# Gather both halves of a pair from one copy of K and V, with six gathered tiles, and start the raw attention earlier

**Trace summary.** One profiled execution on the slowest core, in us unless ns is written; L12 is line 12 of the kernel. 1 busy time (PEld: TensorE's weight loads), 2 busy tenths in 40 slices (PEclk: granted clock), 3 DMA queues, 4 the chain that ended last, 5 costly groups with the idle time before them and its releaser, 6 DMA issues.

```text
span 8496.3 us, 233835 instructions
## 1 busy us (share of the span) xinstructions
PE 7210.6 (85%) x77292; PEld 4687.4 (55%) x77292; DVE 5219.0 (61%) x12139; ACT 3672.4 (43%) x9783; POOL 3289.8 (39%) x9700
## 2 busy tenths in 40 slices
PE   8978899788997889978899788997889978899788
PEld 4555555555555555555555555556555555555555
DVE  4575655756557565575655756557565575655756
ACT  2245622556225562255522555225552255522555
POOL 1245522455224552245521455224552245522545
PEclk9998999889999899988999989998899988999889
DMA  3201132011320113211132111321113211122101
GB/s 101 67 17 28 41 89 67 19 27 41 88 67 19 27 47 81 67 24 23 51 77 67 24 23 53 74 67 25 22 53 74 67 26 21 58 70 67 28 19 58
DMA packets 304147, 416.41 MB, mean 49 GB/s; under 512 B 162769, under 2 KB 175249, under 8 KB 298577
## 3 DMA queue, kind: packets, MB, share of 16 engines
q1 hardware_dynamic: 302928, 401.11, 19.6%
HBM read 85.46 MB, written 67.63 MB: 18 GB/s over the span
## 4 chain that ended last, share of the span: by engine, by line
PE 58%; DVE 21%; ACT 9%; issue 7%; DMA 4%; DVEq 1%; ACTq 0%; POOL 0%; SPq 0%; POOLq 0%
PE PS L644 11%; PE PS L708 8%; PE PS L935 5%; ACT arena L1110 4%; DVE arena L1166 4%; DVE arena L1256 4%; PE PS L860 4%; PE PS L688 4%; PE PS L800 3%; ACT arena L1004 3%; PE PS L869 3%; PE PS L900 3%; PE PS L847 3%; PE PS L676 2%; DVE arena L1363 2%
## 5 line engine op out<-in xcount | busy, mean ns | idle before, releaser
L1004 ACT ACTIVATE arena<-PS 128x128 f32<-128x128 f32 (+4 forms) x4544 | 1671.5, 391 | 1915.0 <-PE PS L644 608.7
L575 POOL COPY arena<-arena 64x129 f32 x6144 | 1527.2, 292 | 1136.5 <-PE PS L906 1089.7
L1166 DVE COPY arena<-PS 64x256 f32<-64x256 f32 (+5 forms) x1656 | 762.9, 473 | 1060.7 <-PE PS L708 532.2
L1166 DVE COPY arena<-arena 64x129 f32 x4096 | 951.8, 293 | 506.0 <-PE PS L906 445.5
L644 PE MATMUL PS<-arena 64*64 64x256 f32 x18432 | 1040.1, 377 | 43.2 <-issue 29.0
L500 POOL TENSOR_TENSOR arena<-arena 128x384 f32<-128x384 f32 x384 | 331.9, 866 | 1638.5 <-PE PS L644 1630.1
L644 PEld LDWEIGHTS PS<-arena 64*64 64x64 f32 x18432 | 739.1, 132 | 368.0 <-issue 156.6
L1256 DVE RECIPROCAL arena<-arena 128x512 f32<-128x512 f32 x256 | 857.6, 3350 | 135.1 <-ACT arena L1052 135.1
L800 PE MATMUL PS<-W,BUF 128*128 128x192 f32 x4096 | 812.9, 346 | 27.2 <-ACT BUF L1032 20.5
L505 POOL TENSOR_TENSOR BUF<-BUF,arena 128x512 f32<-128x512 f32 x256 | 327.4, 1279 | 1296.9 <-ACT arena L1040 1296.9
L840 PE MATMUL PS<-arena 64*64 64x192 f32 x8192 | 674.2, 372 | 152.8 <-POOL arena L575 120.3
(11 more groups left out here) (102 smaller groups left out, 10417.7 us busy)
## 6 DMA issues: line engine op xcount, KB each, us to landing
arena<-arena SPq DMA_DIRECT2D x384, 289.0 KB, 4.5
arena<-arena SPq DMA_DIRECT2D x384, 256.0 KB, 4.6
BUF<-in_x SPq DMA_DIRECT2D x18, 2048.0 KB, 11.5
kv_rows<-arena SPq DMA_DIRECT2D x256, 130.0 KB, 3.2
arena<-kv_rows SPq DMA_DIRECT2D x256, 130.0 KB
arena<-arena SPq DMA_DIRECT2D x256, 128.0 KB, 2.3
out<-BUF SPq DMA_DIRECT2D x64, 512.0 KB, 2.6
arena<-in_taps SPq DMA_DIRECT2D x96, 112.0 KB, 2.8
```

The costliest lines, as they stand in the source:

```text
L575: last = pool.tensor_copy(G[p % GD][0:D, j // 3, j % 3, :], KVB[0:D, bass.ds(off, KVW)])
L1004: return nc.scalar.activation(o, i, ACT.Copy)
L1166: return nc.vector.tensor_copy(o, i)
```

**Old kernel.**

| | before |
|---|---|
| median of three runs | 8511.65 us (8501.63 to 8530.29) |
| the profiled execution's own time | 8498.16 us |
| its span | 8496.3 us |
| granted TensorE clock, mean | 0.928 of full speed |
| TensorE busy, matmul | 7210.6 us (85%) |
| VectorE busy | 5219.0 us (61%) |
| ScalarE busy | 3672.4 us (43%) |
| GpSimd busy | 3289.8 us (39%) |
| chain that ended last | TensorE 58%, VectorE 21%, ScalarE 9%, issue 7%, DMA 4% |

**Reference program.**

```python
# layer 0: multi-scale linear attention on the raw qkv and on a 5x5 depthwise + pointwise "agg" of it
ms = concat([qkv, agg]); q, k, v = split(ms); q, k = relu(q), relu(k)
kv  = einsum('bgnd,bgne->bgde', k, [v, 1])
out = einsum('bgnd,bgde->bgne', q, kv); out = out[..., :-1] / (out[..., -1:] + EPS)
x   = x + conv2d(out, w_proj)
# layer 1: 4 heads of 64; each of 64 query blocks attends to its T = 6 best key blocks ...
blk_scores = einsum('bhnd,bhmd->bhnm', mean(q blocks), mean(k blocks)); lut = top_k(blk_scores, T)
kg, vg = kr[lut], vr[lut]                       # gather of 6 blocks of 64 keys per query block
o_s = softmax(q @ kg.T * scale) @ vg
# ... and linear attention with softmax features over all other blocks
o_l = (c_q @ kv_q) / (c_q . ks_q + EPS) @ proj_lw.T + proj_lb
x = x + out_w @ (o_s + o_l)
```

**Modification.** The two partition halves of `G` are now both gathered from the lower partitions of `KVB`, so that the copies of K into the upper half, half of the copies of V, and the swapping of indices go. The offsets of two neighbouring pairs lie side by side in a row of 32, and GpSimd and ScalarE load those of two pairs at once; VectorE loads four for each pair, now behind the maxima. `G` has six tiles instead of four, in room won by a smaller dynamic DMA scratch. In layer 0 the raw attention stands behind the even pairs 8 to 22 instead of the odd pairs 11 to 23 and the end of the loop; the relu of its queries on GpSimd begins at pair 7 instead of 9. Each hunk is cut to the changed lines and a line around them.

```diff
@@ -42,7 +42,7 @@
 TURN_LAG = 7
-GD = 4
+GD = 6
 LEAD = 2
@@ -62,18 +62,18 @@
     g, m = n // 24, n % 24 - 8
-    return g * HALF_ITEMS + (I_CQ + 2 * (m + 8) if m < 0 else I_CKV + 2 * m + 2 * max(0, (m - 2) // 2))
+    return g * HALF_ITEMS + (I_CQ + 2 * (m + 8) if m < 0 else I_CKV + 2 * m + 2 * ((m + 1) // 2))
...
-    return I_CKV + min(4 * c + 8, 32) + 2 * c if src == 0 else I_LAST + max(2 * c, 4 * c - 4)
+    return I_CKV + 4 * c + 2 + 2 * c if src == 0 else I_LAST + max(2 * c, 4 * c - 4)
...
-    return 1 if any(i == g * HALF_ITEMS + att_item(0, c) + k for g in range(2) for c in range(NCH - 1)
+    return 1 if any(i == g * HALF_ITEMS + att_item(0, c) + k for g in range(2) for c in range(NCH)
                     for k in range(2)) else 0
@@ -132,7 +132,7 @@
         BUF = [sb(f"BUF{k}", [P, KT, L]) for k in range(2)]
-        ARENA = 31110
+        ARENA = 31110 + 2 * 6 * KVW
         arena = sb("arena", [P, ARENA])
@@ -285,8 +285,7 @@
         s_tbe = sem("qk_stored")
-        s_v2 = sem("v_in_both_halves")
-        s_kv2 = sem("kv_in_both_halves")
+        s_v2 = sem("odd_v_in_lower_half")
         s_kvd = sem("kv_of_blocks_stored")
@@ -320,9 +319,10 @@
-        def pair_offsets(hl, p):
-
-            return IDXR[:, hl * 8 * NBLK + 16 * p:hl * 8 * NBLK + 16 * p + 16]
+        def offsets_at(hl, p, at, n):
+
+            start = hl * 8 * NBLK + 32 * (p // 2) + at
+            return IDXR[:, start:start + n]
@@ -420,11 +420,11 @@
                             sp.wait_ge(s_o, hd * NP - NP)
-                        slots = IDXR[:, hl * 8 * NBLK:(hl + 1) * 8 * NBLK].rearrange("o (p s) -> o p s", s=16)
-                        for blk in range(2):
+                        slots = IDXR[:, hl * 8 * NBLK:(hl + 1) * 8 * NBLK].rearrange("o (p s) -> o p s", s=32)
+                        for blk in range(4):
                             for side in range(2):
-                                at, k = 8 * side + 3 * blk, 8 * h + 3 * side
-                                sp.dma_start(slots[:, :, at:at + 3], IDX[blk:blk + 63:2, k:k + 3]
+                                at, k = 12 * side + 3 * blk, 8 * h + 3 * side
+                                sp.dma_start(slots[:, :, at:at + 3], IDX[blk:blk + 61:4, k:k + 3]
                                              ).then_inc(s_ir[hl], 16)
@@ -464,7 +464,7 @@
             pool.wait_ge(s_bias, 2)
-            pool_regs = [pool.alloc_register(f"offset{j}") for j in range(6)]
+            pool_regs = [pool.alloc_register(f"offset{j}") for j in range(12)]
@@ -507,13 +507,13 @@
                             toeplitz(24 * g + m)
-                            if m == 9:
+                            if m == 7:
                                 for k in range(3):
...
                                 settle(pool)
-                            if m >= 9 and m % 2:
-                                chunk = chunk_of(RAW[0], (m - 9) // 2)
+                            if 7 <= m < 23 and m % 2:
+                                chunk = chunk_of(RAW[0], (m - 7) // 2)
                                 pool.tensor_scalar(chunk, chunk, 0.0, None, ALU.max).then_inc(s_qr, 1)
@@ -531,47 +531,33 @@
-                            def k_to_upper(p):
-                                pool.wait_ge(s_tbe, hd * TP + p + 1)
-                                settle(pool)
-                                for w in range(2):
-                                    last = pool.tensor_copy(twos[D:P, 2 * p:2 * p + 2, 1 - w, 0:D],
-                                                            twos[0:D, 2 * p:2 * p + 2, w, 0:D])
-                                last.then_inc(s_kv2, 1)
-
                             for p in range(TP):
...
                                 if p >= 1:
-                                    pool.wait_ge(s_v2, 2 * (hd * TP + p))
-                                if p >= 4:
-                                    pool.wait_ge(s_kv2, hd * TP + p - 3)
+                                    pool.wait_ge(s_v2, hd * TP + p)
                                 settle(pool)
...
                                 settle(pool)
-                                for side in range(2):
-                                    here, there = slice(D * side, D * (side + 1)), slice(D - D * side, P - D * side)
-                                    pool.tensor_copy(twos[there, 2 * p:2 * p + 2, 1, D:2 * D],
-                                                     twos[here, 2 * p:2 * p + 2, 0, D:2 * D]).then_inc(s_v2, 1)
-                                if p >= 3:
-                                    k_to_upper(p - 3)
-                            for p in range(TP - 3, TP):
-                                k_to_upper(p)
-
-                            pool.wait_ge(s_kv2, (hd + 1) * TP)
-                            pool.wait_ge(s_ir[hl], (b * 2 + hp + 1) * 64)
+                                pool.tensor_copy(twos[0:D, 2 * p:2 * p + 2, 1, D:2 * D],
+                                                 twos[D:P, 2 * p:2 * p + 2, 0, D:2 * D]).then_inc(s_v2, 1)
+
+                            pool.wait_ge(s_v2, (hd + 1) * TP)
+                            pool.wait_ge(s_tbe, (hd + 1) * TP)
+                            pool.wait_ge(s_ir[hl], (b * 2 + hp + 1) * 128)
                             settle(pool)
                             for p in range(NP):
-                                pool.load(pool_regs, pair_offsets(hl, p)[:, 0:6])
+                                if p % 2 == 0:
+                                    pool.load(pool_regs, offsets_at(hl, p, 0, 12))
                                 if p >= GD:
...
                                 for j in range(6):
-                                    off = pool.snap(pool_regs[j], min_val=0, max_val=LAST)
+                                    off = pool.snap(pool_regs[6 * (p % 2) + j], min_val=0, max_val=LAST)
                                     last = pool.tensor_copy(G[p % GD][0:D, j // 3, j % 3, :],
@@ -714,8 +700,7 @@
                         pe.wait_ge(s_w2, b * 4 + 2 * g + 1)
-                        conv(range(8, 24), lambda m: m >= 11 and m % 2 and attend_raw((m - 11) // 2))
-                        attend_raw(NCH - 1)
+                        conv(range(8, 24), lambda m: m % 2 or attend_raw((m - 8) // 2))
                         wait_stored(24 * g + 23)
@@ -952,8 +937,8 @@
                     op(OUTG[n % 3][e * D:(e + 1) * D, 256:512], PS[D:P, BANKS[i], 0:256]).then_inc(s_free[e], 1)
-                    if m >= 11 and m % 2:
-                        attend(0, (m - 11) // 2)
+                    if m >= 8 and m % 2 == 0:
+                        attend(0, (m - 8) // 2)
@@ -975,7 +960,6 @@
             conv(range(8, 24), copy)
-            attend(0, NCH - 1)
             for t in range(SUM_ITEMS[1]):
@@ -1011,7 +995,7 @@
             act.sem_inc(s_free[0], 2)
-            act_regs = [act.alloc_register(f"offset{k}") for k in range(2)]
+            act_regs = [act.alloc_register(f"offset{k}") for k in range(4)]
@@ -1093,14 +1077,15 @@
                             def load_offsets(p):
-                                act.load(act_regs, pair_offsets(hl, p)[:, 12:14])
+                                if p % 2 == 0:
+                                    act.load(act_regs, offsets_at(hl, p, 16, 4))
...
                                 for j in range(2):
-                                    off = act.snap(act_regs[j], min_val=0, max_val=LAST)
-                                    last = copy(G[p % GD][D:P, 1, 1 + j, :], KVB[D:P, bass.ds(off, KVW)])
+                                    off = act.snap(act_regs[2 * (p % 2) + j], min_val=0, max_val=LAST)
+                                    last = copy(G[p % GD][D:P, 1 - p % 2, 1 - p % 2 + j, :], KVB[0:D, bass.ds(off, KVW)])
                                 last.then_inc(s_ga, 1)
@@ -1129,8 +1114,9 @@
-                            act.wait_ge(s_kv2, (hd + 1) * TP)
-                            act.wait_ge(s_ir[hl], (b * 2 + hp + 1) * 64)
+                            act.wait_ge(s_v2, (hd + 1) * TP)
+                            act.wait_ge(s_tbe, (hd + 1) * TP)
+                            act.wait_ge(s_ir[hl], (b * 2 + hp + 1) * 128)
                             settle(act)
@@ -1173,7 +1159,7 @@
             MOMENTS = 6
-            DVE_N = 2 * MOMENTS + 4 + 4 * NCH + 3 + 8
+            DVE_N = 2 * MOMENTS + 4 + 4 * NCH + 3 + 7
             mv = MV.rearrange("p (k s) -> p k s", k=KT)
@@ -1312,9 +1298,7 @@
-                        upper = lambda tile: tile.rearrange("p (h k) -> p h k", h=NH)[:, :, 3:6]
                         order.after(copy(IDXF, IU))
-                        order.after(nc.vector.tensor_scalar(upper(IU), upper(IU), 1, None, ALU.bitwise_xor))
                         nc.vector.tensor_scalar(IDX, IU, float(KVW), None, ALU.mult).then_inc(s_idx, 1)
@@ -1386,14 +1370,15 @@
                             def load_offsets(p):
-                                dve.load(dve_regs, pair_offsets(hl, p)[:, 8:12])
```

(14 more changed lines are left out.)

**Effect.** Run time went down by 5.0%.

| | before | after |
|---|---|---|
| median | 8515.72 us (8501.63 to 8530.29) | 8089.42 us (8072.69 to 8094.25) |
| ratio, with its 95% interval | | 0.9496 (0.9474 to 0.9518) |
| the profiled execution's own time | 8498.16 us | 8072.69 us |
| its span | 8496.3 us | 8070.9 us |
| granted TensorE clock, mean | 0.928 | 0.930 |

The account below looks back on a forecast made before the run. The prediction took layer 1's attention steps, chained through VectorE's gathers and maxima and ScalarE's exponentials, to carry most of the gain. 160 us there, 64 in layer 0 and 32 in token steps made 256, so about 8255 us, range 8120 to 8430.

Parts of the forecast that it names:

- Six tiles: Layer 1 attention steps: gathers run directly behind the maxima, next maxima start when scores end; 5 us per head, 160 us.
- The offset loads are rearranged at about equal sum: Offset loads of the engines: their rearrangement was taken to leave the sum about equal, with no gain counted.
- own work, which is nearly full: Layer 1 attention steps: part of the exponentials' 10.7 us wait per head comes back as ScalarE's work.
- Layer 0: Convolution's end: last chunk's reciprocal, moved behind pair 22, runs under pair 23; about 4 us in 16 halves, 64 us.
- Token steps: GpSimd loses the K copies and half the V copies, mostly off the chain; 1 us per head, 32 us.
- the gathers' earlier start: Ahead of the complements: the earlier start of the gathers is hidden under the transfers; no gain counted.
- The strongest way to a slower kernel: Attention steps: VectorE's and GpSimd's gathers hinder each other, 0.15 us a step, 150 us, near 8600 us; slower at 0.05.

**Why the prediction was wrong.**

**The direction and the main place were right.** The forecast was 8255 us, 256 us less than before: 160 us in the attention steps of layer 1, 64 in layer 0 and 32 in the token steps. The kernel took 8089 us, 426 less. Of that 405 us came from the attention steps, where the forecast had put most of the gain; layer 0 and the token steps together gave under 10.

**Six tiles: right in mechanism and nearly in size.** The forecast was that gathers freed from waiting for the matmuls two steps back let VectorE reach the next maxima in time, for 160 us. With the tiles alone added to the kernel before, the time fell to 8312 us, 192 us less. From the end of the scores to the start of the maxima it took 1.17 us a step before and 0.19 us with the tiles (means over steps 4 to 30 of all heads).

**"The offset loads are rearranged at about equal sum" is the step that failed.** This term was put at nothing, with no reason given, and is worth about 208 us: with ScalarE's loads put back alone, two words for each pair, the changed kernel took 8297 us instead of 8089. The forecast had a trace of it in its rows, 4.2 us per head of "issue" ahead of the exponentials, and left it out. It also expected ScalarE's "own work, which is nearly full" to take back a part of what the tiles win. With the old loads that happened: with the tiles alone, the idle time ahead of the exponentials put down to "issue" (the profile shows nothing that they wait for) rose from 129.6 to 214.2 us over the run. With loads of four words, in the changed kernel, this idle time fell to 3.3 us: the exponentials followed each other at 1.83 us, against 2.06 us with the tiles and the old loads and 2.28 us before.

**The main cause, outright.** Two waits held back ScalarE's exponentials in the loop of the attention steps, and the change took away both: VectorE's gather, and with it the next maxima, held back until a tile was free (289 us when the changed kernel gets four tiles again) and ScalarE's offset load of two words held back by the copy ahead of it (208 us). Added to the kernel before one at a time, the tiles gave 192 us, and the rest of the change without the tiles 126 us; together 426 us, more than the sum, since with either wait left in place the other's removal is partly hidden: with the tiles alone the exponentials' "issue" grew to 214 us, and with the rest alone their wait for the maxima was 379 us, where it was 345 before and 108 with both. ScalarE's load was not changed alone in the kernel before.

**Why the loads gained is not their number.** Loading the same four words for every pair, twice as often as in the changed kernel, took 8096 us, the changed kernel's time. In the trace of the kernel before a two-word load on ScalarE took 0.53 us in the mean, mostly 0.49 us, ending with the copy ahead of it; in the changed kernel a four-word load in the same place took 0.31 us and was over before that copy was. What in the two-word form makes it wait is not settled: in the changed kernel with two-word loads put back, those that begin at the same word as the four-word ones took 0.50 us in the mean, so the first address is not it; other lengths were not tried. The Trainium skill's page "DMA: Bandwidth & Descriptors", section "Latency and other measured facts", gives about 600 ns as the floor of a `tensor_load`, and TENSOR_LOAD is the trace's name for these loads. On ScalarE they went below it (0.31 us for four words), and only GpSimd's lay above (0.81 us for twelve); the measurement decides.

**Layer 0: a step missed.** The forecast was that the eighth reciprocal, behind pair 22, "runs under pair 23" and frees 4 us in each half, 64 us. It did run there, and the sums did shrink by 4.8 us per half. But VectorE's steps follow one another in program order, so the copy of pair 23's result had to stand behind the reciprocal: it ended 2.12 us after the convolution instead of 0.96 us, its transfer landed later, and TensorE's first transpose behind it began 1.1 us later, the sums 1.6 us later. And before, the matmuls of two chunks, the seventh and the eighth, had run in that gap, while TensorE would have waited for the transfer (start, length):

```profile
2291.57 3.71 PE L688 MATMUL PS<-arena 128*128 128x512 f32 x8
```

Now both chunks stood inside the convolution, which grew by 2.9 us per half, a cost that the forecast left out. From the first matmul of the convolution to the last of the sums a half took 103.7 us, where it had taken 103.9. With the eighth chunk alone put behind pair 23 the kernel took 8021 us, 68 us less than the changed one, and the convolution, with the seventh chunk still inside it, was 1.0 us longer than before; the size forecast was there, and the place of the chunk gave it away.

**Token steps: won and given back.** They got shorter by the 1.0 us per head that the forecast took, 31.7 us in all. But the complements behind them wait for the K-V sums to go out to memory and back, and the stretch up to them grew by 27.6 us; within it TensorE's idle time for this transfer rose from 82.1 to 140.7 us over the run, which also takes in the earlier start of the gathers. From the start of a head's token steps to its first complement it took 56.8 us before and 56.7 after. The last store of these sums was issued 0.7 us earlier but took 4.7 us to land instead of 4.2 (means); why is not shown. The forecast had seen that the gathers' earlier start is hidden there, and not that the token steps' gain would be lost as well.

**The strongest way to a slower kernel did not show.** VectorE's gather copies, no longer released together with GpSimd's, got shorter rather than longer, 0.27 us each against 0.29 us.

**What to carry to other kernels.**

When a loop is paced by two waits on two engines, price them apart and together: here the tiles alone gave 192 us, the rest of the change alone 126, and all of it 426 us. Idle time that the profile calls "issue" and that stands inside the loop is a price like any other, and it can grow once the wait beside it is gone (129.6 to 214.2 us here); a register load behind a running instruction is a candidate for it. Before hiding a long instruction under other work, ask what stands behind it on its own engine: here a 3.35 us reciprocal was moved under the last pair's matmuls and delayed the 0.86 us copy that the next transfer needed.

**What the runs showed of the hardware.**

On ScalarE a load of two offsets into registers took 0.48 to 0.86 us, mostly 0.49 us, and ended with the copy ahead of it or later, while a load of four mostly took 0.31 us and did not wait for that copy; the next exponential mostly began 0.17 us after the copy or later in the one case (0.47 us at times) and as the copy ended in the other. Over 1024 loads and the steps that hang on them, this was worth about 208 us; what makes the load of two wait is open. On VectorE loads of four words took 0.34 us, and putting them ahead of or behind the maxima made no difference that can be seen (8299 us with all loads put back, 8297 us with ScalarE's alone).
